# A four-layer graph network on one core: last product moved to the nodes, GpSimd arithmetic removed, tables split

**Trace summary.** One profiled execution on the slowest core, in us unless ns is written; L12 is line 12 of the kernel. 1 busy time (PEld: TensorE's weight loads), 2 busy tenths in 40 slices (PEclk: granted clock), 3 DMA queues, 4 the chain that ended last, 5 costly groups with the idle time before them and its releaser, 6 DMA issues. The chain is left out here.

```text
span 5447.6 us, 66937 instructions
## 1 busy us (share of the span) xinstructions
PE 3003.2 (55%) x13524; PEld 2062.4 (38%) x13524; DVE 2684.1 (49%) x10249; ACT 2634.7 (48%) x6571; POOL 3301.4 (61%) x2846
## 2 busy tenths in 40 slices
PE   1222221000554545599997888888699993222266
PEld 1112121000333333355553555554467773222255
DVE  3444443897333333377774333333399992110056
ACT  3655554797111111388884333333377772111178
POOL 4777777687777777311114888888422226777722
PEclk8555555555766767799998888889899996555579
DMA  7434334565333333344443343333333333333388
GB/s 267 91 84 91 84 90 79 185 225 173 64 58 60 60 59 60 81 164 164 164 163 106 87 88 88 88 88 88 73 133 132 133 119 65 60 60 62 51 266 307
DMA packets 403963, 620.54 MB, mean 114 GB/s; under 512 B 91064, under 2 KB 194684, under 8 KB 402240
## 3 DMA queue, kind: packets, MB, share of 16 engines
q1 hardware_dynamic: 216264, 365.30, 20.8%
q0 software_dynamic: 180320, 220.83, 20.3%
q10 hardware_dynamic: 7320, 33.78, 1.6%
HBM read 360.22 MB, written 259.43 MB: 114 GB/s over the span
## 5 line engine op out<-in xcount | busy, mean ns | idle before, releaser
L263 POOL DMA_INDIRECT agg<-msg_out,msg_target x392 | 703.8, 1795 | 163.8 <-issue 113.6
L239 PE MATMUL att_sums<-att_val,att_same 128*128 128x130 f32 x784 | 184.6, 429 | 750.4 <-ACT att_val L433 396.5
L239 PE MATMUL msg_p_sum<-msg_msg,msg_same 128*128 128x128 f32 x1568 | 278.3, 350 | 394.4 <-DVE msg_msg L780 394.4
L283 POOL DMA_INDIRECT msg_x_src<-x,msg_idx x392 | 386.8, 987 | 149.6 <-issue 107.6
L239 PEld LDWEIGHTS att_sums<-att_val,att_same 128*128 128x128 f32 x784 | 171.8, 332 | 762.9 <-issue 762.9
L283 POOL DMA_INDIRECT msg_x_dst<-x,msg_idx x392 | 385.2, 983 | 119.4 <-issue 111.5
L910 PE MATMUL msg_p_src<-ident,msg_u 128*128 128x128 f32 x392 | 128.8, 350 | 586.2 <-DVE msg_u L803 586.2
L997 POOL TENSOR_TENSOR gru_x<-gru_var,power 128x4 f32<-128x4 f32 x98 | 99.5, 1015 | 559.6 <-DVE gru_var L1031 559.6
L239 PE MATMUL conv_sums<-conv_val,conv_same 128*128 128x128 f32 x784 | 181.1, 425 | 465.9 <-ACT conv_val L1454 232.7
L239 PEld LDWEIGHTS msg_p_sum<-msg_msg,msg_same 128*128 128x128 f32 x1568 | 255.9, 256 | 470.7 <-issue 242.3
L263 POOL DMA_INDIRECT agg<-conv_out,conv_target x196 | 314.5, 1605 | 89.0 <-issue 67.2
(11 more groups left out here) (176 smaller groups left out, 10012.8 us busy)
## 6 DMA issues: line engine op xcount, KB each, us to landing
agg<-zero SPq DMA_DIRECT2D x98, 512.0 KB, 4.6
x<-ff_x POOLq DMA_DIRECT2D x98, 262.0 KB, 2.4
nconv_x<-x SPq DMA_DIRECT2D x98, 262.0 KB, 4.9
natt_agg<-agg SPq DMA_DIRECT2D x98, 260.0 KB, 2.8
x<-natt_x POOLq DMA_DIRECT2D x98, 260.0 KB, 2.8
gru_x<-x SPq DMA_DIRECT2D x98, 260.0 KB, 2.7
x<-gru_x SPq DMA_DIRECT2D x98, 260.0 KB, 2.1
ff_x<-x SPq DMA_DIRECT2D x98, 260.0 KB, 2.8
```

The source lines that it names most:

```text
L239: product = nc.tensor.matmul(sums[:, j, 0:columns], K.same[:, s, i, (j - first) * P:(j - first + 1) * P], rows[:, s, i, :], start=(i == fi ...
L263: pool.indirect_dma_start(table[:, :], bass.IndirectOffsetOnAxis(ap=K.target[:, s, j:j + 1], axis=0), out[:, s, j, :], None, compute_op=AL ...
L283: pool.indirect_dma_start(rows[:, s, j, :], None, source[:, :], bass.IndirectOffsetOnAxis(ap=K.idx[:, s, at + j:at + j + 1], axis=0)).then ...
```

**Timings so far.**

| | us |
|---|---|
| median of three runs | 5435.97 |
| the profiled execution | 5449.3 |
| its span in the trace | 5447.6 |
| busy in the span: TensorE | 3003.2 (55%) |
| VectorE | 2684.1 (49%) |
| ScalarE | 2634.7 (48%) |
| GpSimd | 3301.4 (61%) |

**Task.**

```python
h = relu(layernorm(x));  x = x + L0(h)   # cosine attention over edges src <- dst, plus each node itself
h = relu(layernorm(x));  x = x + L1(h, edge_attr_4)    # messages, segment sum on dst, then a gated update
h = relu(layernorm(x));  x = x + L2(h, edge_attr_64)
h = relu(layernorm(x));  x = x + L3(h)

def L2(x, e):                                   # h = 3 * 128 hidden columns
    x_ = layer_norm(x, ln1_g, ln1_b)
    m = leaky_relu(concat([x_[dst], x_[src], e]) @ conv_w1 + conv_b1, 0.01) @ conv_w2 + conv_b2
    x = x + segment_sum(m, dst)
    x_ = layer_norm(x, ln2_g, ln2_b)
    return x + leaky_relu(x_ @ ff_w1 + ff_b1, 0.01) @ ff_w2 + ff_b2

def L3(x):
    deg = segment_sum(ones, src)
    inv_sqrt = rsqrt(deg + 1.0)
    xs = x * inv_sqrt[:, None]
    agg = segment_sum(xs[dst], src) + xs
    return (agg * inv_sqrt[:, None]) @ W.T
```

**Change tried.** The node stage of the convolution is gone. The feed-forward stage now also computes relu of the normalised rows times `inv_sqrt`, transposes it, multiplies by W, stores the product `xw` as the table that the last edge stage gathers from, and writes `x + inv_sqrt * xw` to the output; the last edge stage scales its sums by the source's `inv_sqrt` (kept from msg1's gathered rows) and adds them to the output itself. natt's additions go from GpSimd to TensorE (identity products in PSUM) and VectorE. The gated stage stores three tables: x plus the feed-forward bias, and the rectified rows twice. The second message layer gathers the rectified rows, takes its hidden bias as a 65th attribute row, and makes the leak from PSUM and a scaled copy; in both message layers ScalarE writes the normalised rows and the order of the steps is another.

```diff
 def nodes_attention(...):
-                nc.gpsimd.tensor_tensor(num[:, s % 2, :, :], h[:, s % 2, :, :], agg[:, s, :, 0:D], ALU.add)
-                    last = nc.scalar.activation(mean[:, s % 2, j, :], num[:, s % 2, j, :], ACT.Copy, scale=rden[:, s, j:j + 1])
-                nc.gpsimd.tensor_tensor(x1[:, s, :, 0:D], mean[:, s % 2, :, :], x[:, s, :, :], ALU.add)
-                for j in range(T):
-                    last = nc.vector.bn_stats(stats[:, s % 2, j, :], x[:, s, j, :])
+                pair_stats(nc, stats[:, s % 2, :, :], x[:, s, :, :]).then_inc(stats_ready, 1)
+                    last = nc.vector.scalar_tensor_tensor(x1[:, s, j, 0:D], p_num[s % 2][:, j, :], rden[:, s, j:j + 1],
+                                                          x[:, s, j, :], ALU.mult, ALU.add)
+                nc.tensor.matmul(p_num[s % 2][:, :, :], c["ident"][:, :], agg[:, s, :, 0:D], start=True, stop=False)
+                nc.tensor.matmul(p_num[s % 2][:, :, :], c["w_ident"][:, :], h[:, s % 2, :, :], start=False, stop=True)
...
 def edges_message(...):
         @block.vector
             def leak(g, s):
-                    nc.vector.scalar_tensor_tensor(hid[:, s, i, :], pre[:, i, :], SLOPE, pre[:, i, :], ALU.mult, ALU.max)
+                    nc.vector.tensor_tensor(hid[:, s, i, :], p_hid[i][:, :], pre[:, i, :], ALU.max).then_inc(hid_ready, 1)
             def step(g, k, s):
+                if two and past(g, 1):
+                    leak(g - 1, 1 - s)
+                if past(g, 2):
+                    messages(g - 2, s)
                 dve.wait_ge(src_in[s], 16 * T * (k + 1))
                 dve.wait_ge(dst_in[s], 16 * T * (k + 1))
-                if past(g, 2):
-                    messages(g - 2, s)
-                    dve.wait_ge(flipped, g - 1)
                 if two:
                     moments(g, s)
-                    dve.wait_ge(off_ready, g + 1)
-                for j in range(2 * T):
-                    last = nc.vector.tensor_scalar(u[:, s, j, :], rows, scale, offset, ALU.mult, ALU.add)
-                last.then_inc(u_ready, 1)
-                if two and past(g, 1):
-                    leak(g - 1, 1 - s)
+                    affine(g, s)
                 index_work(nc, dve, K, c, g, k, s, summed, targets_all, not two)
         @block.scalar
+            def slopes(g):
+                if past(g, 1):
+                    act.wait_ge(hid_ready, C * g)
+                for i in range(C):
+                    act.wait_ge(hid_made, C * g + i + 1)
+                    nc.scalar.activation(pre[:, i, :], p_hid[i][:, :], ACT.Copy, scale=SLOPE).then_inc(pre_ready, 1)
             def step(g, k, s):
+                if past(g, 1):
+                    if two:
+                        slopes(g - 1)
...
                 if past(g, 2):
                     sums_out(g - 2, s)
+                if two:
+                    root(g, s)
+                rows(g, k, s)
         @block.tensor
             def step(g, k, s):
                 if past(g, 2):
                     sum_equal(g - 2, s)
+                if past(g, 1):
+                    to_messages(g - 1, 1 - s)
                 pe.wait_ge(u_ready, g + 1)
...
                 last.then_inc(flipped, 1)
-                if past(g, 1):
-                    to_messages(g - 1, 1 - s)
                 pe.wait_ge(src_t_ready, g + 1)
                 pe.wait_ge(dst_t_ready, g + 1)
                 pe.wait_ge(attr_in[s], 16 * (k + 1))
                 if past(g, 1):
-                    pe.wait_ge(pre_ready if two else hid_ready, C * g)
+                    pe.wait_ge(hid_ready, C * g)
...
 def nodes_gated(...):
+                nc.vector.tensor_tensor(xb[:, s, :, :], x2[:, s, :, :], c["fb2_row"][:, :, :], ALU.add)
-                sp.dma_start(block_of(x2_v, g), x2[:, s, :, :])
+                sp.dma_start(block_of(xb_v, g), xb[:, s, :, :])
+                sp.dma_start(block_of(h2_v, g), h2[:, s, :, :])
                 sp.dma_start(block_of(y_v, g), h2[:, s, :, :])
...
 def nodes_feedforward(...):
-                nc.gpsimd.tensor_tensor(biased[:, s, :, :], x[:, s, :, 0:D], c["fb2_row"][:, :, :], ALU.add)
         @block.vector
+            def results(g, k, s):
+                for j in range(T):
+                    last = nc.vector.scalar_tensor_tensor(res[:, s, j, :], xw[:, s, j, :], isq[:, s, j:j + 1],
+                                                          x3[:, s, j, :], ALU.mult, ALU.add)
         @block.scalar
             def step(g, k, s):
                 hidden(g, s)
                 if ahead(g, groups, 1):
                     flip_out(g + 1, (s + 1) % RING)
+                if past(g, 4):
+                    own_flip_out(g - 4, (s - 4) % RING)
...
                 if past(g, 2):
                     root3(g - 2, (s - 2) % RING)
+                if past(g, 3):
+                    own_rows(g - 3, (s - 3) % RING)
+                if past(g, 5):
+                    products(g - 5, *before(k, s, 5))
         @block.tensor
+            def own_flip(g, s):
+                for j in range(T):
+                    last = nc.tensor.transpose(p_own[:, j * P:(j + 1) * P], own[:, s % 2, j, :], c["ident"][:, :])
+            def weigh(g, s):
+                for j in range(T):
+                    last = nc.tensor.matmul(p_w[:, j, :], own_t[:, s % 2, j * P:(j + 1) * P], c["w3"][:, :],
+                                            start=True, stop=True)
             def step(g, k, s):
...
                 if ahead(g, groups, 1):
                     flip(g + 1, (s + 1) % RING)
+                if past(g, 4):
+                    own_flip(g - 4, (s - 4) % RING)
+                if past(g, 5):
+                    weigh(g - 5, (s - 5) % RING)
                 if past(g, 1):
                     outputs(g - 1, (s - 1) % RING)
...
 def edges_convolution(...):
-                    last = nc.scalar.activation(val[:, s, j, :], x_dst[:, s, j, 0:D], ACT.Relu, scale=..., bias=...)
-                nc.scalar.activation(out[:, s, :, :], sums[s][:, :, :], ACT.Copy).then_inc(out_ready, 1)
+                nc.vector.tensor_tensor(out[:, s, :, :], sums[s][:, :, :],
+                                        isq_src[:, bass.ds(T * g, T)].unsqueeze(2).to_broadcast([P, T, D]), ALU.mult)
...
-def nodes_convolution(nc, c, x3_v, agg_v, out_v, groups):
```

More of the change, by code:

```diff
@@ L22 @@
 A0 = D + 2
-X1 = D + 2
-X2 = D + 2
-X3 = D + 3
+X1 = D + 3
 LN_EPS = 1e-5
@@ L531, in _, with step @@
         def _(pool):
-            def store(g, s):
+            def step(g, k, s):
                 pool.wait_ge(x1_ready, g + 1)
                 pool.dma_start(block_of(x1_v, g), x1[:, s, :, :].rearrange("p t d -> p (t d)")).then_inc(x1_out[s], 16)
-            def step(g, k, s):
-                if past(g, 2):
[L538 to L553, removed]
             sweep(pool, groups, step, RING)
[L555 to L558, removed]
             for s in range(RING):
@@ L628, in _ @@
[L628 to L633, removed]
+                nc.vector.reciprocal(inv[:, s % 2, :], std[:, s % 2, :]).then_inc(inv_ready, 1)
+                dve.wait_ge(den_ready, g + 1)
+                nc.vector.reciprocal(rden[:, s, :], den[:, s % 2, :]).then_inc(rden_ready, 1)
@@ new lines, in affine1, with step @@
+            def affine1(g, s):
+                dve.wait_ge(std1_ready, g + 1)
+                nc.vector.reciprocal(x1[:, s, :, D], std1[:, s % 2, :]).then_inc(inv1_ready, 1)
+                dve.wait_ge(inv1_ready, g + 1)
+                nc.vector.scalar_tensor_tensor(x1[:, s, :, D + 1], by_row(stats1[:, s % 2, :, :])[:, :, 1], -1.0,
+                                               x1[:, s, :, D], ALU.mult, ALU.mult).then_inc(x1_ready, 1)
+            def step(g, k, s):
+                moments(g, k, s)
+                if past(g, 1):
+                    affine(g - 1, (s - 1) % RING)
+                if past(g, 4):
+                    affine1(g - 4, (s - 4) % RING)
+                if past(g, 3):
+                    sums(g - 3, *before(k, s, 3))
@@ L635, in _, with roots @@
+            sweep(dve, groups, step, RING)
+            affine(groups - 1, (groups - 1) % RING)
+            affine1(groups - 4, (groups - 4) % RING)
+            for g in range(groups - 3, groups):
+                sums(g, g // RING, g % RING)
+                affine1(g, g % RING)
         @block.scalar
         def _(act):
+            def roots(g, k, s):
+                act.wait_ge(stats_ready, g + 1)
+                if past(g, 2):
+                    act.wait_ge(inv_ready, g - 1)
+                nc.scalar.activation(std[:, s % 2, :], by_row(stats[:, s % 2, :, :])[:, :, 2], ACT.Sqrt, scale=1.0 / D,
+                                     bias=c["ln_eps"][:, :]).then_inc(std_ready, 1)
+                act.wait_ge(agg_in[s], 16 * (k + 1))
+                if past(g, RING):
+                    act.wait_ge(x1_out[s], 16 * k)
+                nc.scalar.activation(sdeg[:, s, :], agg[:, s, :, D + 1], ACT.Sqrt, bias=c["one"][:, :]
```

(148 more changed lines are left out.)

481 lines of the change are left out of this document (159 added, 322 removed).

**Outcome.** The kernel now needs 1.5% more time.

The changed kernel takes 5511.29 us (median of four runs, 5510.66 to 5512.0) against 5430.53 us: a ratio of 1.0146, 95% interval 1.0128 to 1.0164. It is slower by 1.5%, where a gain was forecast.

What follows compares the result with a forecast made beforehand. The prediction took VectorE, TensorE, DMA or GpSimd's issues to bound the various stages. Its terms, -265 + 180 - 40 + 10 + 95, gave about -20 us, and 5 us less for a stage boundary: 5410 us, range 5290 to 5530.

Steps and rivals of the forecast that it cites:

- 5 us for a stage boundary: Whole kernel: one stage boundary fewer, 5 us less on top of the sum of about -20 us.
- Removing the closing node stage: Last node stage, from near 5180 us to the end, DMA share 1.01: its removal gives about -265 us.
- The feed-forward stage with the moved products: Feed-forward node stage: takes the moved transposes and products, 7.85 us per group instead of 6.0, about +180 us.
- The attention node stage: Bound by VectorE: fused sums, paired statistics and the end of GpSimd's additions save about 40 us.
- the gated stage: Gated stage: one more VectorE pass and one more store behind a full TensorE, +10 us.
- The second message stage: Second message stage: the new order serialises TensorE, 21.5 us against 19.6 per group, about +95 us.
- the way to the other side: Idle gaps lower TensorE's clock in the message stage, ScalarE's waits stretch feed-forward: about 5560 us; chance of slower 0.32.

**Why the prediction was wrong.**

The forecast of 5410 us was about 100 us too low and on the wrong side. Its sum had five terms of stages, and 5 us for a stage boundary that the stage times do not show by itself; four terms held and one failed. That 5511 us still lies inside the stated 5290 to 5530 is luck in part: had the feed-forward stage cost what it was priced at, 37.5 us more, the time would have been about 5549.

- Removing the closing node stage was put at 265 us and gave 257.2.
- The feed-forward stage with the moved products was put at +180 us and took 142.5 more (756.4 for 613.9). The mechanism, TensorE full and ScalarE close behind, held: 99.48 and 93.36 of 100 us. The base of 6.0 us per group was too low; before the change it was 613.9 / 98 = 6.3, and after it 7.7. TensorE's moved work was priced at 155 us from a lower clock that the last stage did not have in the row used (1.00); it took 173.7.
- The attention node stage was put at -40 us and gave -33.1; the gated stage was put at +10 and did not move (656.0 and 656.1), since TensorE stays full there.
- The second message stage was put at +95 us and took 210.0 more (1210.8 for 1000.8). This is the step that failed, and it turned a gain into a loss: the other stages together gave 147.2 us. That the new order would serialise TensorE's loop was right; the size was not: 21.5 us per group were forecast, and the mean from 3000 to 3800 us was 23.9, against 19.6 before. The forecast put 4.5 us of idle time, for sums that wait for the leak and the bias addition and for evictions that nothing covers, on 16.9 us of products. In one step these two gaps were 2.09 and 1.84 us. Missing from the sum were a third gap and the clock. The third gap, 2.02 us before the transposes, is TensorE's wait for ScalarE's normalised rows. And behind the other two gaps TensorE ran at about half its rate: the first four pairs of hidden products took 6.30 us from start to start (3416.75 to 3423.05, at a granted clock of 0.50 up to 3422.00) where four pairs at the full rate take 4 x 0.86 = 3.4, and the sums took 3.53 us (clock 0.54) where they take 1.95 with the gap before them gone. Against the full rate that is 4.4 us per group. Not all of it was new, since the old step ran its output product in 4.57 us for 2.84: from 3000 to 3700 us TensorE's busy time rose from 16.5 to 18.1 us per group, and 5.8 us were idle. The forecast named the lower clock only as the way to the other side, and its 23.5 us per group there came near the measured 23.9; it should have stood in the sum.

The main cause of the measured outcome is the order of the steps in the second message stage, above all that ScalarE copies the equal-key sums of group g-2 before it takes the root and writes the normalised rows of group g. The copy waits for sums that TensorE has only begun, the rows come 2 us after TensorE has run out of work, and the gap before the transposes is followed, after 1.1 us of transposes, by the gap behind them. With this copy alone moved behind the rows, and all else as changed, the kernel took 5277.81 us instead of 5511.29. With the normalisation moved ahead of all work on earlier groups it took 5233.95 us, with the orders of all three engines as they were 5216.04 us, which is 4.0% below the kernel before the change. With VectorE's bias addition alone moved ahead of the leak, the second such wait, it took 5357.55 us. The gains of the single moves do not add up, because at about 5220 us GpSimd's issues set the pace of the stage again.

Three other explanations fell as the main cause: the leak still read PSUM and ScalarE still wrote the rows in the runs at 5233.95, 5221.25 and 5216.04 us, so neither the hidden banks nor the slower engine is to blame, and turning TensorE's own order back as well changed 5221.25 us into 5216.04 only. What that order costs while TensorE's loop sets the pace was not run.

The Trainium skill, in "Perfetto Trace Analysis", section "Tensor Engine Instruction (MATMUL, LD_WEIGHTS)", says that ScalarE, VectorE and GpSimd execute strictly in the order of issue. The trace agrees: ScalarE stood idle 5.10 us before the copy of the sums with the statistics of the next group ready for the last 2.46 us of it.

The forecast also took it that the stage could at best stay at its old 19.6 us per group. With the old orders it takes 914.0 us against 1000.8 before, because the change also ended a stretched add: GpSimd's adds in this stage had a mean of 2034 ns before (from 3000 to 3800 us) and 1606 after. The new order hid this gain of some 87 us. The traces point at VectorE's leak, which read SBUF alone before the change and reads PSUM now; no run put a leak from SBUF beside an add again.

**What to carry to other kernels.**

In a software pipeline the order of the steps on each in-order engine is part of the critical path: a step that waits for fresh work of another engine belongs behind the steps whose inputs are ready. Before reordering, write down the loop through all engines with every hand-over, and look at whether the rows, copies and evictions in it are still covered by another product. And price gaps on TensorE as idle time and, where the trace shows the granted clock falling behind them, as products at half rate too: here 5.8 us of idle time per group, and 4.4 us in one step.

**What the runs showed of the hardware.**

Two gaps of nearly the same total cost differently in two runs. With VectorE's bias addition alone moved ahead of the leak, TensorE idled 2.36 and 1.58 us with only the transposes, about 1.1 us, between them; the hidden products then began at 2.05, 1.92 and 1.91 us a pair, at a granted clock of 0.50. With the normalisation alone moved ahead it idled 2.25 and 1.58 us with sums, output product and transposes, about 5.6 us, between them; they began at 1.10 and 1.02 us, at a clock of 1.00. Over 3200 to 3300 us the clock was 0.83 in the first case and 0.97 in the second, and the stage took 1054.4 and 930.5 us. A third run, with only ScalarE's copy of the sums moved, idled 2.01 and 1.58 us in the places of the second, and its hidden products too began at 1.10 us and a clock of 1.00. The Trainium skill, in "TensorE: Matmul & The Clock Gate", section "What's actually happening", gives TensorE two rates, 1.2 and 2.4 GHz; the pairs at 1.7 us from start to start and at 0.86 us agree.

VectorE's leak, when it reads SBUF alone, holds GpSimd's issues. Before the change one of the four adds of a group took 2.9 to 3.5 us where its like took 1.6. In 43 of the 44 steps from 2990 to 3850 us it ended 1.49 to 1.51 us after the leak did, whether it had begun 0.09 us before the leak or 0.19 us after its start. With the leak from SBUF put back under the old orders it began beside a gather instead: 33 gathers took 1.08 to 1.35 us, where 34 took 0.94 to 0.95 under the leak from PSUM, and the kernel took 5228.46 us for 5216.04. Why the add lost more than the gather stays open.
